# A selective scan: the loop body on the engines holds twelve periods instead of six

### What does this kernel compute?

```python
def _ssm_layer(x, A_log, Dp, W_dbc, W_dt, b_dt):      # three layers, D_MODEL = N_STATE = 64
    A = -jnp.exp(A_log)
    dbc = jnp.einsum('ble,ce->blc', x, W_dbc)
    delta, Bm, Cm = jnp.split(dbc, [DT_RANK, DT_RANK + N_STATE], axis=-1)
    delta = jax.nn.softplus(jnp.einsum('blr,er->ble', delta, W_dt) + b_dt)
    dA = jnp.exp(delta[..., None] * A)
    dBx = (delta * x)[..., None] * Bm[:, :, None, :]
    def combine(c1, c2):
        a1, h1 = c1
        a2, h2 = c2
        return (a1 * a2, h1 * a2 + h2)
    _, hs = jax.lax.associative_scan(combine, (dA, dBx), axis=1)
    y = jnp.einsum('blen,bln->ble', hs, Cm)
    return y + Dp * x
...
# x is (64, 750, 64); after the first and the second layer two time steps are averaged: 750, 375, 187
h = _L0_tok_ref(x, ...)                    # the three layers above
h = h + _L0_attn_ref(_layernorm(h), ...)   # a GRU over 187 steps
h = h + _L0_ffn_ref(_layernorm(h), ...)    # eight experts, two per token
```

### What does the change do?

The number of periods in a loop body becomes a constant, 12 in place of 6. The number of turns, the straight periods left over at the end of a layer, and the multipliers of the turn in the period's number and in the semaphore counts follow from it. What a period does is unchanged. The looped stretches begin at periods 2, 152 and 227 and have 145, 70 and 32 periods to divide.

```diff
+PERIODS = 12
...
-                n = (b - a + 1) // 6
+                n = (b - a + 1) // PERIODS
                 out.append(("loop", a, n))
                 nxt = FIRST[l + 1] + 2 if l < 2 else TOTAL + 2
-                out += [("one", p) for p in range(a + 6 * n, nxt)]
+                out += [("one", p) for p in range(a + PERIODS * n, nxt)]
...
-                        for j in range(6):
-                            period(i * 6 + (a + j), (a + j) % 3, layers(a + j), a + j)
+                        for j in range(PERIODS):
+                            period(i * PERIODS + (a + j), (a + j) % 3, layers(a + j), a + j)
...
         def thirds(c, c0):
-            return turn[0] * 2 + (c0 // 3 + 1)
+            return turn[0] * (PERIODS // 3) + (c0 // 3 + 1)
         def halves(c, c0):
-            return turn[0] * 3 + (c0 // 2 + 1)
+            return turn[0] * (PERIODS // 2) + (c0 // 2 + 1)
```

### What did one profiled run look like?

The page is one execution under the profiler, slowest core; times in us unless marked ns, Lnnn a source line. Parts: engine busy times, 40 slices in busy tenths (PEclk is TensorE's granted clock), DMA queues, the critical chain, the costliest instruction groups (busy, mean ns, idle before and its releaser), DMA issues. The chain is left out here.

```text
span 7475.2 us, 168062 instructions
## 1 busy us (share of the span) xinstructions
PE 5906.9 (79%) x49521; PEld 3507.4 (47%) x49521; DVE 5816.2 (78%) x7479; ACT 4772.8 (64%) x11257; POOL 6177.2 (83%) x2676
## 2 busy tenths in 40 slices
PE   5777787787777787788777777777878777589979
PEld 3444444444444444444444444444444444356645
DVE  5888888888888888888888888888888888643368
ACT  5767676676776776777666666666767677333322
POOL 6999999999999999999999999999999999500000
PEclk9999999999999999999989899998999899855569
DMA  3222222222222222222333333333333333200000
GB/s 91 56 55 55 55 54 55 56 55 54 54 55 55 55 56 54 55 54 55 76 65 66 64 65 66 66 66 66 68 78 67 66 67 68 61 2 0 0 2 16
DMA packets 1410997, 406.15 MB, mean 54 GB/s; under 512 B 1219953, under 2 KB 1346116, under 8 KB 1409365
## 3 DMA queue, kind: packets, MB, share of 16 engines
q1 hardware_dynamic: 1410133, 395.07, 23.4%
HBM read 273.33 MB, written 121.48 MB: 53 GB/s over the span
## 5 line engine op out<-in xcount | busy, mean ns | idle before, releaser
L341 POOL TENSOR_TENSOR h<-h 128x1024 f32<-128x1024 f32 x2624 | 6123.8, 2379 | 263.8 <-DVE h L398 225.8
L511 ACT ACTIVATE h<-psD 128x480 f32<-128x480 f32 (+1 forms) x6312 | 3481.8, 592 | 1511.7 <-PE psD L602 1428.2
L398 DVE TENSOR_TENSOR h<-h,psX 128x1024 f32<-128x1024 f32 x2630 | 3199.5, 1220 | 1047.5 <-POOL h L341 682.1
L602 PE MATMUL psD<-row,al 128*128 128x160 bf16 x16832 | 2007.2, 242 | 747.4 <-ACT h L511 606.3
L602 PEld LDWEIGHTS psD<-row,al 128*128 128x128 bf16 x16832 | 1324.4, 101 | 1388.4 <-ACT h L511 1095.1
L614 PE MATMUL psC<-h,cz 128*32 128x320 f32 x16832 | 1653.2, 467 | 7.4 <-DVE h L398 4.0
L394 DVE TENSOR_TENSOR psX<-psX,bt 128x1024 f32<-128x1024 f32 x1315 | 1610.3, 1225 | 18.8 <-PE psX L544 17.7
L544 PE MATMUL psX<-rdx,sel 128*128 128x256 bf16 x5260 | 869.8, 289 | 557.3 <-DVE h L398 417.6
L544 PEld LDWEIGHTS psX<-rdx,sel 128*128 128x128 bf16 x5260 | 417.2, 99 | 1241.2 <-issue 739.4
L541 PE MATMUL psX<-ua,ub 128*128 128x256 bf16 x5260 | 877.8, 291 | 49.7 <-DVE h L398 35.9
L541 PEld LDWEIGHTS psX<-ua,ub 128*128 128x128 bf16 x5260 | 599.5, 151 | 503.0 <-DVE h L398 236.9
(11 more groups left out here) (135 smaller groups left out, 4434.1 us busy)
## 6 DMA issues: line engine op xcount, KB each, us to landing
ub<-ubd SPq DMA_DIRECT2D x526, 90.0 KB
ua<-uad SPq DMA_DIRECT2D x2104, 22.5 KB
row<-ud SPq DMA_DIRECT2D x263, 157.5 KB
row<-ud SPq DMA_DIRECT2D x263, 135.0 KB
ud<-d SPq DMA_DIRECT2D x526, 60.0 KB, 1.9
y<-ysb SPq DMA_DIRECT2D x1315, 16.0 KB, 2.5
yld<-y SPq DMA_DIRECT2D x450, 40.0 KB
row<-ud SPq DMA_DIRECT2D x263, 67.5 KB
```

The source lines that it names most:

```text
L341: nc.gpsimd.tensor_tensor(now, now, before, ALU.mult).then_inc(S["s_u"], 1)
L398: nc.vector.tensor_tensor(now, now, new, ALU.add).then_inc(S["s_h"], 1)
L511: nc.scalar.activation(hb[ke][:, :, :, :, e0:e0 + ne].rearrange("p a t x e -> p (a t x) e"), psD[i % 2][:, 0:ne * COLS].rearrange("p (e c) ...
L602: last = nc.tensor.matmul(psD[i % 2][:, v * COLS:(v + 1) * COLS], al[:, 16 * q + j + v, :], row[k][:, j + v, :], start=True, stop=True)
```

### How fast was the old version?

| | us |
|---|---|
| time, median of 3 runs | 7481.47 (7478.56 to 7483.15) |
| the profiled execution: its own time | 7476.97 |
| the profiled execution: span | 7475.2 |
| GpSimd (POOL) busy | 6177.2 (83%) |
| TensorE (PE) busy | 5906.9 (79%) |
| VectorE (DVE) busy | 5816.2 (78%) |
| ScalarE (ACT) busy | 4772.8 (64%) |

### What happened to the run time?

The edit saved 1.0% of the run time.

The kernel with twelve periods in a body takes 7410.69 us (median of 5 runs, 7401.13 to 7414.15) against 7483.15 us of the kernel before, timed beside it (7478.56 to 7487.99): the ratio is 0.9896, 95% interval 0.9885 to 0.9907, a gain of 72 us by the medians and of 70 to 86 us by the interval. The forecast direction came.

What follows compares the result with a forecast made beforehand. The prediction took GpSimd to bound the kernel in the scan. Fewer turns were to give 14 us in layer 0 and 36 us in layers 1 and 2, 50 us, of which 48 were kept: 7433 us, between 7408 and 7464.

Steps and rivals of the forecast that it cites:

- The forecast direction: Whole kernel: faster by over 0.2% with chance 0.88, within 0.2% 0.08, slower 0.04.
- GpSimd bounds layer 0: In the scan GpSimd's multiplies, 6123.8 us busy, bound the kernel; gain only from the 263.8 us idle before them.
- The stop at the jump: At a loop's turn the instruction stream must restart on TensorE and ScalarE; TensorE stands 4.97 us in layer 1.
- The strongest case against: Stops come from fetching behind in long straight code or SyncE register work; about 7500 us; slower had chance 0.04.
- that the instruction stream would not suffer: Code is fetched along the run in either form, and straight periods at layer ends run at the loop's speed.
- the price of a turn in layer 0: GpSimd's waits at a turn in layer 0 leave about 1.2 us a turn; 12 turns less give 14 us.
- 36 us forecast: Layers 1 and 2: a turn costs about 4 us; 6 + 3 turns less give 36 us.
- register work on this queue: SyncE's queue, part of the opposing case: a doubled body keeps the stops or adds some of 5 us; about 7500 us.

### Why the gain was larger than predicted

**The main cause of the gain is fewer stops of TensorE and ScalarE at the turns of layer 0.** Of the 66 us between the two profiles layer 0 has 35.5, layer 1 20.5 and layer 2 10.9. In layer 0 the twelve periods that stood behind a turn before, and behind none after, fell from 25.72 to 23.29 us: 29 of the 35.5. With twelve periods on TensorE and ScalarE alone layer 0 lost 38 us, with twelve on the other three engines alone nothing (1 us more). At a turn of layer 0 ScalarE stands 5.0 us and TensorE 3.8 us, GpSimd 0.2 us.

**What was right.** GpSimd bounds layer 0; its busy time did not change (6123.8 and 6124.7 us), and what was gained is idle time taken away (263.8 to 196.0 us before its multiplies). The stop at the jump is real. The instruction queues carried as much as before (11.1 MB). The strongest case against was that stops are made by long straight code and stay with a doubled body, or grow. In time that did not come: in layer 0 the period behind a turn stayed as long as it was (25.7 and 25.6 us) and came half as often.

**What was half right: that the instruction stream would not suffer.** With the doubled body the jump of layer 0 grew from 0.3 to 2.9 us on VectorE and from 0.3 to 2.8 us on SyncE. Both are hidden there: twelve periods on SyncE, VectorE and GpSimd alone left layer 0 at 3593.7 us against 3592.6. And the straight periods at the ends of layers 1 and 2 do not run at the speed of the loop, as the prediction had it, but faster: mostly 23.3 us against 24.2 to 24.7.

**The step that failed: the price of a turn in layer 0.** The prediction took two waits of GpSimd at one turn, 0.57 and 1.16 us, subtracted 0.50 us as an ordinary period's, and had 1.2 us, 14 us for 12 turns. Measured over the twelve freed periods it is 2.4 us, 29 us; another 5 us came from the other looped periods and 1.5 from outside the loop. Three things made it small. The 0.50 us should not have been subtracted: it is not a wait of every period, since undisturbed multiplies follow one another every 2.33 us (64 in 149.15 us), a period can take 23.3 us, and the periods of a body other than the first average 23.48. A third wait of the same period, 0.32 us, was left out. And the turn picked was a cheap one: the period behind it took 25.44 us, the mean over 23 turns is 25.71. Together they make up most of the missing 1.2 us (0.50, 0.32 and 0.28).

**Layers 1 and 2: the size came near (36 us forecast, 31 found in the profiles), and that is luck in part.** The prediction let a turn there cost 4 us because transposes and the averaged input hang on the stop, and 9 turns less give 36 us. In layer 1 the period behind a turn took 29.41 us, 5.2 more than the others. The dearness is a second stop of TensorE, 2.4 to 3.2 us long and 1 us after the first. It hangs on where the loop's head lies: 100 instructions put once into TensorE's stream ahead of layer 1, with every body left at six periods, removed it at all ten turns and took the period behind a turn from 29.41 to 26.10 us. The change removed it too (26.29 us), by moving the code and not by its longer body. A jump of VectorE of 3.0 us in the same turns looked guilty and was not: shortened to 0.3 us by a shift of its code, it left the period behind a turn at 29.18 us. The Trainium skill's page Runtime: NRT & Kernel Launch (Instruction fetch mechanics) has code fetched in order, in blocks of 256 instructions; a head close to the end of a block would then wait for two fetches. It would fit a stop that always comes behind the same six instructions, and the shift that removed it. That this is what happens on TensorE is argued, not shown.

In the looped stretch of layer 1 the five periods freed of a turn gave 29 us and the four that kept one 11 us, but the other 51 rose by 28.5 us together, from 24.2 to 24.8 us each. In layer 2 the loop gained nothing (24.75 and 24.72 us a period on average): 8.5 of its 10.9 us lie in the six periods that became straight.

**What bounds the loops of layers 1 and 2 was not seen.** It is SyncE's queue, with 31 DMA issues of 0.70 us and about 3 us of register instructions a period, 24.6 us, over GpSimd's 23.3. The looped periods of layer 1, turns included, average 24.99 us before, 24.80 after and 24.65 with the second stop alone removed, so what is done about the turns ends near the queue's 24.6. With SyncE alone turned into straight code in those layers, and every other engine still turning there, the kernel took 100 us less (7378.62 against 7478.81 us; 92 us of the profile's 103 lie in layers 1 and 2): the periods other than the first of a body fell from 24.2 to 23.4 us and from 24.5 to 23.4. The prediction did name register work on this queue, but as the way to a slower kernel. The change profits from it by accident: 60 and 24 instead of 66 and 30 periods are looped, and the twelve that became straight took 7 us less in layer 1 (4 of them a turn's) and 8.5 us less in layer 2.

**What stays open.** In layer 1 the parts do not add up: the second stop's removal alone gave 20 us in the profiles, twelve periods on SyncE, VectorE and GpSimd alone 15, the change both together 20.5. The full queue, which takes back what a turn saves, is a reason, and the scatter is another: four profiles with the same code of TensorE and SyncE ran from 1852.6 to 1869.8 us in layer 1, so single profiles fix these parts to some 10 us only, and the kernel before's was the longest of the four. Timed, the removal of the second stop was worth 13 us by the medians (ratio 0.9987, 0.9978 to 0.9996), less than ten turns of 2.7 us. In layer 0 the profiles in which no engine's loop there was changed ran from 3591.8 to 3594.6 us but for one, the run with SyncE straight in the later layers, at 3581.6 us, and why that one was 11 us shorter is not known. The three with twelve periods on TensorE and ScalarE there took 3554.7 to 3557.1, so at least 24 us are clear of that scatter. Why layer 2 was 4 to 13 us longer than before in the three runs with twelve periods on TensorE in layer 0 and six on SyncE in layer 2 stays open too. The timed gain, 70 to 86 us by its interval, is also a little over the 66 us of the two profiles.

### What carries over to other kernels?

Measure the price of a loop's turn as the length of the period after it less the length of the others, averaged over many turns and without the period with which the loop is entered (34 us here, behind no turn), and take the floor from the starts of the bounding engine's instructions. Two waits picked from one turn gave half the price here. Look at each engine's own jump, and at whether it stands in the path: VectorE's grew from 0.3 to 2.9 us and cost nothing, while those of TensorE and ScalarE cost 2.4 us a turn. A fix of one stop shows in the time only as far as the next bound allows. An engine that only issues DMAs can be the bound of a loop through its register work, which shows as a queue that hardly waits (31 us of 1380 here).

### What did the runs show of the hardware?

- On SyncE, VectorE and GpSimd a taken jump took 0.2 to 0.3 us, or 2.5 to 4.0 us. VectorE with 314 recorded instructions in the body took 0.29 us, with 626 2.89 us; with 362 it took 3.0 us in one place and 0.31 us in another 56 instructions further on, in the same loop. Shifted by 90 instead, the loop of layer 2 went from 2.93 to 0.31 us.
- TensorE took 3.4 to 5.6 us and ScalarE 2.5 to 7.0 us for a turn, even with six periods. In the loop of layer 0 TensorE's alone cost the period 2.1 us and ScalarE's alone 1.2 us, both at once 2.4.
- A loop's head in the wrong place can cost a second stop right after the first: 2.3 to 3.4 us at every turn of layer 1 in every run with TensorE's code as before, always behind the same six recorded instructions, gone with 100 more instructions ahead of it.
- The same DMA issues took 24.6 us a period on SyncE with addresses in registers, and left it room to wait in 23.3 us with constants.
